# The bias and the key maximum are added to keys and values by VectorE instead of TensorE, in a new order of work

### Which function is being tuned?

```
emb = layernorm(x) + ctx
k = emb @ wk + bk;   v = emb @ wv + bv;   q = emb @ wq + bq
ek = exp(k - max over tokens of k)             # one maximum per batch and channel
ew = exp(w - max over keys of w)               # w: a band of position biases
num = ew @ (ek * v);   den = ew @ ek
y = sigmoid(q) * num / den
a = layernorm(y @ wo + bo + emb) * gamma + beta
x = x + tanh(g_xattn) * layernorm_gb(relu(a @ w1 + b1) @ w2 + b2 + a)
x = x + tanh(g_ffn) * ternary_ffn(layernorm(x))
```

### What does the change do?

The bias matmul is taken out of `keys_values`, and with it TensorE's wait for the bias, the tile of ones and the splitting of the bias. `bk` and `bv` are loaded repeated on all 128 partitions. VectorE adds the bias of 128x512 to keys and values while it copies them from PSUM to SBUF; the exponential reads this copy and writes to PSUM, and the product reads its half of values. ScalarE's copy of the values goes. All lists of steps and the table of banks are new; of these only the beginnings are shown.

```diff
         def keys_values(b, t):                                  # TensorE
-                wait(pe, bias_ok, b, 1)
                 wait(pe, embT_lo_ok, b, 2)
                 pe.wait_ge(lo_ok["wkv"], 1)
-                pe.wait_ge(lo_ok["bv"], 1)
                 bank_wait(b, "kv", t)
                 dst, c = bank(b, "kv", t), slice(TILE[t] * P, (TILE[t] + 1) * P)
-                nc.tensor.matmul(dst, ones_r[:], bias_row[:], start=True, stop=False)
                 product(dst, [(embT_hi[:, k, c], embT_lo[:, k, c], wkv_hi[:, k, :], wkv_lo[:, k, :])
-                              for k in range(ND)], begun=True).then_inc(kv_ps.sem, 1)
+                              for k in range(ND)]).then_inc(kv_ps.sem, 1)
...
             def exp_keys(b, t):                                 # ScalarE
-                wait(act, kv_ps, b, t + 1)
-                nc.scalar.activation(bank(b, "kv", t)[:, 0:D], bank(b, "kv", t)[:, 0:D], ACT.Exp).then_inc(ek_ok.sem, 1)
-
-            def copy_values(b, t):
-
-                wait(act, kv_ps, b, t + 1)
-                wait(act, ekv_ok, b, t - 1)
-                nc.scalar.activation(v_f[:, t % 2, :], bank(b, "kv", t)[:, D:2 * D], ACT.Copy).then_inc(v_ok.sem, 1)
+                wait(act, kvb_ok, b, t + 1)
+                nc.scalar.activation(bank(b, "kv", t)[:, 0:D], kv_f[:, t % 2, 0:D], ACT.Exp).then_inc(ek_ok.sem, 1)
...
-            def bias_v():                                       # VectorE, once, at the start
-                dve.wait_ge(load["vectors1"], 16 * VECTORS1)
...
-            def bias_parts(b):                                  # VectorE
-                m = bank(b, "mx")[0:1, 0:D]
+            def bias(b):
                 wait(dve, mrow_ps, b, 1)
-                nc.vector.tensor_tensor(m, bkv_row[:, 0:D], m, ALU.subtract).then_inc(mrow_ok.sem, 1)
-                wait(dve, mrow_ok, b, 1)
-                wait(dve, kv_ps, b, 0)
-                nc.vector.tensor_copy(bias_row[0:1, 0:D], m).then_inc(bias_hi_ok.sem, 1)
-                wait(dve, bias_hi_ok, b, 1)
-                nc.vector.tensor_tensor(bias_row[32:33, 0:D], m, bias_row[0:1, 0:D],
-                                        ALU.subtract).then_inc(bias_ok.sem, 1)
+                wait(dve, kvb_ok, b, 0)
+                nc.vector.tensor_tensor(bias_all[:, 0:D], bk_all[:], bank(b, "mx")[:, 0:D], ALU.subtract).then_inc(bias_ok.sem, 1)
+
+            def add_bias(b, t):
+                wait(dve, kv_ps, b, t + 1)
+                wait(dve, bias_ok, b, 1)
+                wait(dve, ekv_ok, b, t - 1)
+                nc.vector.tensor_tensor(kv_f[:, t % 2, :], bank(b, "kv", t), bias_all[:], ALU.add).then_inc(kvb_ok.sem, 1)

             def weighted(b, t):
                 wait(dve, ek_ok, b, t + 1)
-                wait(dve, v_ok, b, t + 1)
-                nc.vector.tensor_tensor(bank(b, "kv", t)[:, D:2 * D], bank(b, "kv", t)[:, 0:D], v_f[:, t % 2, :],
+                wait(dve, kvb_ok, b, t + 1)
+                nc.vector.tensor_tensor(bank(b, "kv", t)[:, D:2 * D], bank(b, "kv", t)[:, 0:D], kv_f[:, t % 2, D:2 * D],
                                         ALU.mult).then_inc(ekv_ok.sem, 1)
...
+            fetch_wqo()                                         # SyncE's list, its beginning
             fetch_positions()
             fetch_w2()
-            fetch_wqo()
-            fetch_w1()
+            fetch_wkv()
             fetch_x(0, 0)
             fetch_ctx(0, 0)
             fetch_ctx(0, 1)
             fetch_x(0, 1)
+            fetch_w1()
             fetch_gate()
             fetch_x_again(0)
-            fetch_wkv()
+            fetch_vectors()
             fetch_x(1, 0)
-            fetch_vectors()
...
-            bias_v()                                            # VectorE's list, its beginning
-            position_max()
             wo_lower()
             wq_lower()
+            position_max()
             tile_stats(0, 0, 0)
             tile_stats(0, 0, 1)
             mean_variance(0, 0, 0)
+            wkv_lower()
```

More of the change, by code:

```diff
@@ L203, in flamingo_layer @@
         kT_ps, kmax_ok, mx_ok = count("kT_ps", 2), count("kmax_ok", 2), count("mx_ok", 2)
-        mrow_ps, mrow_ok, bias_hi_ok, bias_ok = (count(n, 1) for n in ("mrow_ps", "mrow_ok", "bias_hi_ok", "bias_ok"))
+        mrow_ps, bias_ok = (count(n, 1) for n in ("mrow_ps", "bias_ok"))
         q_ps, th_ok = count("q_ps", 2), count("th_ok", 2)
-        kv_ps, ek_ok, v_ok, ekv_ok, e_hi_ok, e_lo_ok = (
-            count(n, 4) for n in ("kv_ps", "ek_ok", "v_ok", "ekv_ok", "e_hi_ok", "e_lo_ok"))
+        kv_ps, kvb_ok, ek_ok, ekv_ok, e_hi_ok, e_lo_ok = (
+            count(n, 4) for n in ("kv_ps", "kvb_ok", "ek_ok", "ekv_ok", "e_hi_ok", "e_lo_ok"))
         s_ps, s_hi_ok, s_lo_ok = (count(n, 1) for n in ("s_ps", "s_hi_ok", "s_lo_ok"))
@@ L1520, in max_bias @@
                 wait(dve, kmax_ok, b, 2)
+                dve.wait_ge(load["vectors1"], 16 * VECTORS1)
                 for h in range(ND):
@@ L1657, in _ @@
             dve.wait_ge(const_ok, 5)
-            nc.vector.tensor_copy(ones_r[:], ones).then_inc(dve_const_ok, 1)
             nc.vector.tensor_copy(ident_h[:], ident[:]).then_inc(dve_const_ok, 1)
@@ L1678, in _ @@
             ewT_lower(2)
+            ewT_lower(3)
             far_weights()
-            ewT_lower(3)
             emb_lower(0, 0)
             bit_scale(0)
+            emb_lower(0, 1)
+            key_max(0, 0)
             tile_stats(1, 0, 0)
-            wkv_lower()
             tile_stats(1, 0, 1)
-            emb_lower(0, 1)
+            key_max(0, 1)
+            bit_clip(0)
+            max_bias(0)
+            tile_stats(1, 0, 2)
             mean_variance(1, 0, 0)
-            key_max(0, 0)
-            key_max(0, 1)
-            tile_stats(1, 0, 2)
-            max_bias(0)
             tile_stats(1, 0, 3)
-            bit_clip(0)
             mean_variance(1, 0, 1)
-            bias_parts(0)
             w1_lower()
             b1_whole()
+            bias(0)
+            add_bias(0, 0)
+            add_bias(0, 1)
             weighted(0, 0)
+            add_bias(0, 2)
             weighted(0, 1)
             e_lower(0, 0)
+            add_bias(0, 3)
             e_lower(0, 1)
             weighted(0, 2)
+            weighted(0, 3)
             e_lower(0, 2)
+            e_lower(0, 3)
             tile_stats(2, 0, 0)
-            weighted(0, 3)
+            tile_stats(2, 0, 1)
             bit_scale(1)
-            tile_stats(2, 0, 1)
+            mean_variance(2, 0, 0)
             tile_stats(2, 0, 2)
-            mean_variance(2, 0, 0)
             tile_stats(2, 0, 3)
+            bit_clip(1)
+            sum_lower(0)
+            bit_scale(2)
             mean_variance(2, 0, 1)
-            e_lower(0, 3)
-            bit_scale(2)
+            gated(0, 0)
             emb_lower(1, 0)
+            gated(0, 1)
             key_max(1, 0)
@@ L1718, in _ @@
             max_bias(1)
-            bit_clip(1)
             bit_clip(2)
-            sum_lower(0)
-            bias_parts(1)
-            gated(0, 0)
             inverse(0, 0)
-            gated(0, 1)
+            inverse(0, 1)
+            divided(0, 0)
+            divided(0, 1)
+            bias(1)
+            y_lower(0, 0)
+            add_bias(1, 0)
+            add_bias(1, 1)
             weighted(1, 0)
-            divided(0, 0)
-            inverse(0, 1)
-            y_lower(0, 0)
-            divided(0, 1)
+            y_lower(0, 1)
+            add_bias(1, 2)
             e_lower(1, 0)
             weighted(1, 1)
-            y_lower(0, 1)
             weighted(1, 2)
+            first_residual(0, 0)
             e_lower(1, 1)
-            weighted(1, 3)
-            first_residual(0, 0)
             tile_stats(0, 1, 0)
             tile_stats(0, 1, 1)
-            e_lower(1, 2)
+            first_residual(0, 1)
+            add_bias(1, 3)
             mean_variance(0, 1, 0)
-            first_residual(0, 1)
-            e_lower(1, 3)
             tile_stats(0, 1, 2)
             tile_stats(0, 1, 3)
+            weighted(1, 3)
             mean_variance(0, 1, 1)
+            e_lower(1, 2)
+            e_lower(1, 3)
             sum_lower(1)
@@ L1782, in _ @@
+            mean_variance(0, 2, 0)
+            tile_stats(0, 2, 3)
             key_max(2, 1)
-            emb_lower(2, 1)
+            mean_variance(0, 2, 1)
             max_bias(2)
+            bias(2)
+            add_bias(2, 0)
             n1_lower(1, 0)
-            bias_parts(2)
-            second_residual(0, 0)
             n1_lower(1, 1)
-            tile_stats(0, 2, 0)
-            tile_stats(0, 2, 1)
-            second_residual(0, 1)
-            mean_variance(0, 2, 0)
-            tile_stats(0, 2, 2)
@@ L1807, in _ @@
+            mean_variance(0, 3, 1)
             e_lower(2, 1)
-            mean_variance(0, 3, 1)
-            weighted(2, 2)
+            hidden_lower(1, 0)
             token_max(0, 0)
+            e_lower(2, 2)
             token_scales(0, 0)
-            weighted(2, 3)
```

(335 more changed lines are left out.)

997 lines of the change are left out of this document (453 added, 544 removed), and 16 rows, old and new, of the table BANK.

### What does the profiler show before the change?

How to read it: one execution, slowest core, us unless ns; L and a number is a source line. 1 busy time by engine, 2 the same in 40 slices (tenths; PEclk the granted TensorE clock), 3 DMA queues, 4 the chain that set the end, 5 groups by cost and what they waited for, 6 DMA issues and landing times.

```text
span 553.5 us, 10265 instructions
## 1 busy us (share of the span) xinstructions
PE 505.9 (91%) x3270; PEld 412.3 (74%) x3270; DVE 426.3 (77%) x974; ACT 380.0 (69%) x627; POOL 245.2 (44%) x384
## 2 busy tenths in 40 slices
PE   0389999999999999999999999999999999999474
PEld 0378788988877887788877897788778877877332
DVE  3883997766899769976999679975988688858564
ACT  2667866648576877697667877677658866877474
POOL 3654106229512870359223951277114922547410
PEclk9998999999999999999999999999999999999588
DMA  7835001101200211011200120012001100010101
GB/s 258 259 92 190 2 0 39 40 1 38 77 2 1 78 40 39 1 40 38 78 1 12 67 76 2 1 46 70 1 2 39 40 0 1 14 62 5 37 3 38
DMA packets 25608, 25.31 MB, mean 46 GB/s; under 512 B 3538, under 2 KB 24532, under 8 KB 25556
## 3 DMA queue, kind: packets, MB, share of 16 engines
q1 hardware_dynamic: 24720, 24.65, 14.0%
q10 hardware_dynamic: 836, 0.01, 0.1%
HBM read 20.46 MB, written 4.19 MB: 45 GB/s over the span
## 4 chain that ended last, share of the span: by engine, by line
PE 82%; DVE 6%; issue 3%; ACT 3%; POOL 2%; DMA 2%; SPq 1%; ACTq 1%; POOLq 0%; DVEq 0%
PE ps L2348 53%; PE ps L2488 10%; PE ps L2515 5%; PE ps L2507 3%; PE ps L2417 3%; PE ps L2393 1%; PE ps L2365 1%; PE ps L2442 1%; ACT hqT L874 1%; PE ps L2425 1%; DVE ps L1555 1%; DMA bkv_row<-in_L_xattn_bv_dram 1%; PE ps L2356 1%; DMA x_in<-in_x_dram 1%; PE ps L2318 1%
## 5 line engine op out<-in xcount | busy, mean ns | idle before, releaser
L436 POOL TENSOR_TENSOR mv<-mv,cols 128x2 f32<-128x2 f32 x64 | 12.6, 197 | 169.1 <-DVE mv L1504 169.1
L822 ACT ACTIVATE h_hi<-ps,cols 128x512 fp32r<-128x512 f32 x64 | 44.0, 690 | 51.6 <-PE ps L2348 51.3
L2348 PE MATMUL ps<-w_hi,h_hi 128*128 128x256 f32 x256 | 74.9, 292 | 0.0
L2348 PE MATMUL ps<-w_hi,h_lo 128*128 128x256 f32 x256 | 71.4, 279 | 0.0
L2348 PE MATMUL ps<-w_lo,h_hi 128*128 128x256 f32 x256 | 71.4, 279 | 0.0
L874 ACT ACTIVATE hqT<-ps,cols 128x1024 bf16<-128x1024 f16 x32 | 35.6, 1113 | 32.0 <-PE ps L2507 31.9
L1555 DVE RECIPROCAL ps<-ps 128x512 f32<-128x512 f32 x16 | 53.7, 3359 | 4.3 <-PE ps L2425 4.3
L2348 PE MATMUL ps<-n1T_hi,w_hi 128*128 128x512 f32 x128 | 52.2, 408 | 1.1 <-DVE y_lo L1572 1.0
L1590 DVE TENSOR_TENSOR h_lo<-ps,h_hi 128x512 fp32r<-128x512 f32 x64 | 42.7, 684 | 12.6 <-ACT ps L827 12.3
L2348 PE MATMUL ps<-n1T_hi,w_lo 128*128 128x512 f32 x128 | 50.6, 395 | 0.0
L2348 PE MATMUL ps<-n1T_lo,w_hi 128*128 128x512 f32 x128 | 50.5, 394 | 0.0
(11 more groups left out here) (180 smaller groups left out, 1508.2 us busy)
## 6 DMA issues: line engine op xcount, KB each, us to landing
x_in<-in_x_dram SPq DMA_DIRECT2D x16, 256.0 KB, 2.9
emb<-in_ctx_dram SPq DMA_DIRECT2D x16, 256.0 KB, 3.0
work<-in_x_dram SPq DMA_DIRECT2D x8, 512.0 KB, 3.7
out_dram<-work SPq DMA_DIRECT2D x16, 256.0 KB, 2.1
work<-in_L_xattn_w_dram SPq DMA_DIRECT2D x2, 1024.0 KB, 10.0
place_c<-in_L_xattn_pos_bias_dram SPq DMA_DIRECT2D x1, 1024.0 KB, 7.4
work<-in_L_ffn_w_gate_dram SPq DMA_DIRECT2D x1, 1024.0 KB, 5.7
work<-in_L_ffn_w_up_dram SPq DMA_DIRECT2D x1, 1024.0 KB, 6.2
```

The source lines that it names most:

```text
L822: nc.scalar.activation(h_hi[:, m % RING, :], bank(b, "h", m), ACT.Relu, bias=b1_col[:, m:m + 1]).then_inc(h_hi_ok.sem, 1)
L2348: last = nc.tensor.matmul(dst, lhsT, rhs, start=(i == 0 and not begun), stop=(i == n - 1 and ends))
```

### What were the times without the change?

| what | before |
|---|---|
| time, median of 3 (range) | 554.49 us (552.69 to 555.13) |
| profiled execution: its time; its span | 555.27 us; 553.5 us |
| TensorE matmul busy | 505.9 us (91%) |
| TensorE weight load busy | 412.3 us (74%) |
| VectorE busy | 426.3 us (77%) |
| ScalarE busy | 380.0 us (69%) |
| GpSimd busy | 245.2 us (44%) |
| mean granted TensorE clock | 0.974 |
| chain that ended last: TensorE; VectorE; ScalarE; DMA | 82%; 6%; 3%; 2% |

### Faster or slower?

Faster: a run takes 1.4% less time than it did.

| what | after | before |
|---|---|---|
| time, median (range) | 545.98 us (544.45 to 548.38, 4 runs) | 554.32 us (552.69 to 555.13, 4 runs) |
| ratio to before, 95% interval | 0.9857 (0.9814 to 0.9900) | |
| profiled execution: its time; its span | 548.38 us; 546.5 us | 555.27 us; 553.5 us |
| TensorE matmul busy | 493.5 us (90%) | 505.9 us (91%) |
| VectorE busy | 433.8 us (79%) | 426.3 us (77%) |

A forecast was written before the change was run, and what follows sets the result against it. The prediction took TensorE to set the time from about 90 us on. Its terms summed as 554.5 - 7.7 (matmuls) + 2 (single waits) - 3 (start) = 545.8 us; it forecast 545.5 us, range 539 to 551.

The forecast's parts named there:

- TensorE bounds the kernel in the middle: From about 90 us on, TensorE sets the time: busy 59.93 of 60 us between 256 and 316 us.
- The removed matmuls are worth 7.7 us: The 32 bias matmuls on TensorE's chain, 1.4% of it, go without replacement: -7.7 us, about 1 us per batch.
- VectorE's added 15.2 us are hidden, with 2 us for single waits: VectorE's new sums, net +15.2 us or 1.9 us a batch, stay under TensorE's time; single waits add 2 us.
- the case that `e_lo` comes late in every batch: VectorE's in-order queue delivers e_lo late, putting all 15.2 us on the path: 562 us; any slower result had chance 0.06.
- The start gains 3 us: At the start, bias splitting goes and wo_lo moves earlier, but the position load stands second in its queue: -3 us.
- The end is unchanged: The last 53.5 us, with TensorE busy 34.79 us, have no keys and little new order: 0 us change.

### Why was the prediction right, and which of its terms were not?

**The outcome.** The kernel went from 554.3 to 546.0 us because TensorE, which sets the time from about 90 to 490 us, has less to do and still hardly waits: in about one batch it was busy 60.34 us before and 58.72 us with the change, and idle 0.06 and 0.28 us. A batch took 60.42 us and takes 58.99 us, 1.43 us less. About half of that, 0.68 us, is the removed matmul: put back alone, it gave a batch of 59.67 us and a time of 550.8 us, about 5 us more in all. The other half comes with the new lists: the matmuls that are left stand in another order and take less time (with the matmul put back, as many and as large matmuls as before were busy 59.42 us), by at most 0.3 us on any one line of the program; why they take less was not tested. Neither half of the change gave a faster kernel alone. The new sums under the old lists took 571.5 us (ratio 1.032), the new lists with the old bias matmul 563.0 us (1.015). In that last run the lists' gain on TensorE was there, but TensorE waited 0.6 us a batch for VectorE behind the three steps of the split bias. Both runs lost most of their time ahead of the fifth batch (13.2 and 12.9 us), and each is one placement of the steps, so they do not show that no other lists would do.

**TensorE bounds the kernel in the middle: right.** It was busy 59.93 of 60 us before and 59.73 after, and the chain of the changed kernel runs on TensorE all through a batch.

**The removed matmuls are worth 7.7 us: probably too large.** That was their share of the chain. Put back alone they cost about 5 us; the intervals of the two runs reach from 2.5 to 7.7 us, but the batch, at 0.68 us, points to 5.4 us for eight. Each matmul took 0.23 to 0.44 us of the chain before, 1.24 us in one batch, but the products behind it were shorter for it: in the new lists the four matmuls put back took 1.05 us of a batch's chain, and all its products together 39.42 us, where they took 39.74 us without them. Here a share of the chain was more than its removal gave.

**VectorE's added 15.2 us are hidden, with 2 us for single waits: right in its result, not in its argument.** The size was right: TensorE's idle time rose by 0.22 us a batch, which would be 1.8 us in eight. The argument was that VectorE has 51.5 us of work in a batch of 59 us (51.1 us was measured) and so room to spare. It has none where it matters: with each new sum made twice by VectorE, 2.5 of the 2.7 us added per batch were paid and the time rose to 565.7 us, while making the sums for the values alone, half as wide, won 0.1 us a batch. VectorE's list is full from the feed-forward's products to `e_lo` (18.34 of 19.05 us in one batch), and with more work there TensorE waits at the end of that stretch. So the sums are free only because in the new lists that stretch just fits. Left in the old lists, the sums lay on the chain, and the kernel took 571.5 us, more than the 562 us that the prediction gave for the case that `e_lo` comes late in every batch; but there TensorE waited for `e_lo` only 0.2 us a batch and mostly for ScalarE's `hqT` (0.9 us), which on the chain stood behind VectorE's list, so the path was not the one named.

**The start gains 3 us: wrong in sign.** The splitting of the bias did leave VectorE, but the first transposes of `emb` came at 31.1 us instead of 26.5 us. The row to look at was not VectorE's but ScalarE's: w2 was split at 17.73 us instead of 11.51 us, its low part held GpSimd until 24.25 us, and the first batch's normalisation stands behind it there. In this stretch TensorE's granted clock also shows more of its lower level of 1.2 GHz: its mean was 0.83 in both 20 to 40 and 40 to 60 us, where before it was 1.00 and 0.83, behind a first wait of TensorE of 23.2 us instead of 18.3 us. Loading wq and wo behind w2 again did not help (first transposes at 31.3 us), since ScalarE's list now asks for wo first and wo then came at 16.81 us. What makes the loads late is mostly that `bk` and `bv` are now loaded repeated on 128 partitions, 128 KB each instead of 1 KB. Two runs separate this from the order of loads: first the new sums under the old order of loads, with the repeated rows, then the new order of loads with the old single rows:

```profile
15.70 1.91 ACT L707 ACTIVATE w_hi<-work 128x2048 fp32r<-128x2048 f32 x1 [9.25 <-DMA work<-in_L_xattn_w_dram]
...
14.15 1.91 ACT L709 ACTIVATE w_hi<-work 128x2048 fp32r<-128x2048 f32 x1 [5.78 <-DMA work<-in_L_xattn_w_dram]
```

Against 11.51 us before and 17.73 us with the change, the repeated rows cost 3.6 to 4.2 us and the new order 2.0 to 2.6 us; in three other executions with the change's loads w2 was split at 16.63 to 17.66 us, so the part of the order is the less sure one. What happens between these loads stays open. By the fifth batch all but 0.8 us of the loss was made up.

**The end is unchanged: not quite.** From the seventh batch's transposes to the end of the span it is 213.8 us instead of 218.8 us. The two batches in it account for 2 x 1.43 = 2.9 us. The rest goes with the new lists: with them and the old bias matmul it was 214.6 us, though the batch there was no shorter than before; with the new sums under the old lists it was 219.4 us. Runs that differ little from the changed kernel lie at 211 to 214 us, so a difference of 2 us here is not firm.

**So the total was hit by terms that offset each other.** The matmuls gave some 2 to 3 us less than counted, and the start lost where 3 us of gain had been put; against that, the new lists gave about 0.75 us a batch, which was not in the sum. That TensorE's shorter work would show and VectorE's added work would not was foreseen; that the forecast came within 0.5 us was luck.

### What carries over to other kernels?

Work moved off the engine that sets the time onto one that is "only" 83% busy can be free or ruinous by where it stands in that engine's list: here the same sums gave 0.986 with new lists and 1.032 with the old ones, part of that in the first batches. Before counting on spare time, look at the stretch ahead of the wait that the other engine would feel, and not at the average. What a matmul takes on the chain need not be what its removal gives: here matmuls of 1.05 us of a batch's chain gave 0.68 us. And a small load that is made large, as the two bias rows were, can hold up the loads that the start waits for.

### What did the runs show of the hardware that was not expected?

A VectorE subtraction with both inputs in SBUF took 4.43 us (`wkv_lo`, 128x1024) while GpSimd ran its own subtraction of 4.53 us; the same instruction took 1.21 us in the kernel before, with GpSimd idle:

```profile
29.52 1.21 DVE L1419 TENSOR_TENSOR wkv_lo<-work,wkv_hi 128x1024 fp32r<-128x1024 f32 x1
```

In the changed kernel it began at 20.91 us and ended at 25.34 us, 1.09 us behind the end of GpSimd's at 24.25 us, so it seems to have been held for nearly all of it, and GpSimd's next small step then took 1.17 us instead of 0.20 us. With the old load order it began later, at 22.20 us, took 3.27 us, and ended again 1.09 us behind GpSimd's. The 3.00 us of `wo_lo` that the prediction took from the chain before look like the same: there it ran from 15.49 us, beside GpSimd's subtraction of 13.50 to 18.03 us, and in the changed kernel, with GpSimd idle, it took 0.69 us. The Trainium skill's page "SBUF — State Buffer", section "SBUF: two separate sides", says that a VectorE instruction with two SBUF inputs and a GpSimd instruction that reads SBUF exclude each other for a whole instruction; these rows agree with that.
